# A four-layer graph network on one core: node steps skewed one deeper, attention's division moved behind the turn, the node's own last product moved to the closing stage

## The chip, the cores and the metric

The kernel runs on one core of a Trainium2 chip. The metric is the time of one execution on the device, in microseconds (us). A node stands for a row of 128 numbers; everything is fp32 but for a few small tables.

## The reference, cut to what matters

12,500 nodes and 200,000 edges, sorted by destination, go through four layers; after each comes x = layernorm(x + layer(x)).

```
layer 0: segment_sum(w_e * (x W + b)[src], dst)          # out: sums per node
layer 1: relu(msg) summed per node, then x@W_res + relu([x, sum] @ W_upd + b)
layer 2: attention of 4 heads of 32 columns:
         out = segment_sum(v * exp(score - max)) / segment_sum(exp(score - max)); out + x@Wr + br
layer 3: h = x @ weight[-1] + bias[-1] + segment_max over edges of (x @ weight[rel] + bias[rel])[src]
```

## The kernel before, in words

Nodes are padded to 98 blocks of 128 (`NB`, `P`), in 14 steps of 7 blocks (`STEPS`, `STEP`). Four edge phases alternate with four node phases: prologue, edges 0, node phase 1, edges 1, node phase 2, edges 2 (attention), node phase 3, edges 3 (maximum), node phase 4. They do not overlap: each phase ends with all its DMAs landed, its semaphores cleared and a barrier of all engines.

`node_phase` is written once for all four. A step loads seven blocks of the layer's input and, in phase 1, the four partial sums (`ins`); adds what the edge phase has summed (`acc`, kept in SBUF feature by node, so it needs a product or a transpose on TensorE: `aggregate`, into `agg_ps`); takes mean and variance per node (bn_stats, bn_aggr, `mv`); the root on ScalarE (`dev`), its reciprocal and the shift on VectorE (`inv`, `shift`); scales the rows on ScalarE (`xh`); turns them on TensorE (`turn`, `tr_ps`), copies the turned rows on ScalarE (`xT`); multiplies them with the next layer's weights side by side (`multiply`, `w`, `cat` columns, into the slots `mm_ps`); adds the bias on VectorE (`add_bias`) into `res_out`, part of it into `tab`. GpSimd scatters the result rows to a table in DRAM, one indirect DMA a block, and SP stores the rest (`stores`). In phase 4 there is no product: the scaled rows themselves are scattered to the output.

The order of work is written out by hand. `in_steps(eng, stages)` runs for s = -lead ... 13 each stage for step s + lead. Before the change the leads are: SP load 3, store 0; TensorE multiply 0, aggregate 2, turn 1; ScalarE root, scaling and copy of one step together 1; VectorE add_bias 0, in phase 3 `ratios` 2, `normalise` 1 (phase 1: normalise first); GpSimd scatter 0. Inputs, scaled and turned rows and results have two buffers each; statistics have one. In phase 3 `ratios` divides numerator by denominator (`acc[:, 0]`, `acc[:, 1]`) over all 896 columns while they still lie feature by node, where each head's denominator is repeated in 32 partitions; the quotient is then transposed. Phase 3's product has 640 columns: four edge types and the node's own (`own`, identity added to its weights so that x is contained), which goes to `own3` in DRAM, is loaded in phase 4 and added to the maxima.

The edge phases work in quads of four tiles of 128 edges, 392 quads in all. GpSimd gathers rows by an indirect DMA per tile (`Gathered`, two groups of 16 tiles), up to eight quads ahead of TensorE. `edges_sum1` starts with the load of a table of all nodes (`tab`, 6,272 KB) and then asks for the indices of the first group; `edges_max3` starts on VectorE with a memset of `acc` and only then computes the first indices.

## Time and profile before

| what | value |
|---|---|
| median of 3 runs | 10494.84 us (10492.33 to 10508.22) |
| the profiled execution, its own time | 10510.06 us |
| its span, first to last instruction | 10508.3 us |
| mean granted TensorE clock | 0.821 |
| TensorE / VectorE / ScalarE / GpSimd busy | 64% / 49% / 33% / 72% |
| DMA | 1150.33 MB, mean 109 GB/s |

The busy shares are means over phases with different limits, so they say little on one of them; what a phase waits for is read from the order of time inside it. Starts are in us from the span's start. A timeline row is: start, duration, engine, line, operation, output <- input, shape, count, and in brackets the idle time of the engine before it and what ended it. "issue" is time in which the engine waited for nothing that the profile shows. A row of a windows view has the window, its length, then the busy us (and count) of TensorE, its weight loads, VectorE, ScalarE and GpSimd, then granted clock, DMA share and GB/s. The granted clock is a share of full speed; 0.50 and 1.00 are its two levels. The end of the chain that ended last is phase 4's scatters, one after the other.

### The profile page before, as it was taken

The page shows a single profiled execution, that of the slowest core. Times are in us where ns is not written, and L with a number is a line of the kernel's source. Part 1 is how long each engine was busy: PE and PEld are TensorE (multiplying, and loading weights), DVE is VectorE, ACT ScalarE, POOL GpSimd, SP SyncE. Part 2 cuts the span into 40 slices and gives each one's busy share as a digit, 9 for nine tenths or more (in the row PEclk, how much of TensorE's full clock was granted, in tenths as well). Part 3 has the DMA queues.
Part 4 walks back from the last instruction along what each step waited for, and adds up shares of the span by engine and source line. Part 5 has one row for each costly group of instructions (what it writes and reads, how often), then busy time and mean ns, then how long its engine had stood idle before and what let it go on. Part 6 is the DMA issues. An engine that isn't in the chain of part 4 may idle for free. (4 is left out here: it accounts for less than half of the span.)

```text
span 10508.3 us, 186491 instructions
## 1 busy us (share of the span) xinstructions
PE 6738.4 (64%) x44080; PEld 5814.6 (55%) x44080; DVE 5113.5 (49%) x10177; ACT 3432.7 (33%) x11766; POOL 7513.8 (72%) x6864
## 2 busy tenths in 40 slices
PE   1355555555554699999996577777775455555553
PEld 1244444444442488888883477777773255555553
DVE  3344444444444533333334677878785533333333
ACT  0122222222221244444442355555552133333333
POOL 5688888888886577777772577777772277777776
PEclk6677777777776899999997899999997677777776
DMA  6444444444446644444443466666663222222222
GB/s 191 73 54 54 54 54 54 54 52 54 54 54 134 194 132 131 132 135 132 133 132 107 134 180 177 180 179 180 180 179 92 94 80 80 80 80 80 80 80 80
DMA packets 1050246, 1150.33 MB, mean 109 GB/s; under 512 B 309721, under 2 KB 788124, under 8 KB 1049856
## 3 DMA queue, kind: packets, MB, share of 16 engines
q0 software_dynamic: 429632, 591.51, 28.9%
q1 hardware_dynamic: 568870, 531.76, 16.7%
q10 hardware_dynamic: 51648, 25.96, 0.9%
q8 instruction: 38, 0.62, 0.0%
q14 instruction: 58, 0.48, 0.0%
HBM read 820.56 MB, written 328.04 MB: 109 GB/s over the span
## 5 line engine op out<-in xcount | busy, mean ns | idle before, releaser
L436 POOL DMA_INDIRECT acc<-edge_sums,edge_ix x1568 | 2421.9, 1545 | 535.0 <-issue 290.7
L803 POOL DMA_INDIRECT edge_rows<-kv,edge_ix x1568 | 1534.5, 979 | 526.4 <-issue 452.2
L803 POOL DMA_INDIRECT edge_rows<-a,edge_ix x1568 | 1483.1, 946 | 510.0 <-issue 464.2
L803 POOL DMA_INDIRECT edge_rows<-types,edge_ix x1568 | 1483.0, 946 | 502.9 <-issue 471.1
L476 PE MATMUL edge_sum_psum<-edge_weighted,edge_equal 128*128 128x128 f32 x3136 | 512.5, 316 | 1362.8 <-ACT edge_weighted L492 1362.8
L476 PEld LDWEIGHTS edge_sum_psum<-edge_weighted,edge_equal 128*128 128x128 f32 x3136 | 465.4, 228 | 1378.2 <-issue 1378.2
L947 DVE TENSOR_TENSOR edge_spread<-edge_rel,edge_place_psum 128x512 f32<-128x512 bf16 x784 | 503.6, 684 | 1230.4 <-PE edge_msg_psum L891 1221.6
L465 PE MATMUL edge_row_psum<-edge_tab,edge_spread 128*128 x6272 | 920.8, 307 | 0.0
L465 PEld LDWEIGHTS edge_row_psum<-edge_tab,edge_spread 128*128 128x128 f32 x6272 | 843.2, 216 | 109.2 <-issue 109.2
L888 PEld LDWEIGHTS edge_msg_psum<-rows_tab,edge_spread 128*128 128x128 f32 x6272 | 777.7, 195 | 193.5 <-issue 193.5
L1017 PE MATMUL edge_in_psum<-keep_ident,edge_rows 128*128 128x128 f32 x1568 | 332.2, 348 | 853.6 <-DMA edge_rows<-types,edge_ix 851.6
L1085 DVE TENSOR_TENSOR edge_hot<-edge_place_psum,edge_last 128x512 f32<-128x512 f32 x392 | 271.2, 692 | 1217.9 <-PE edge_red_psum L1036 1206.3
L1195 PE MATMUL edge_q_psum<-rows_tab,edge_spread 128*128 x6272 | 801.1, 283 | 95.8 <-DVE edge_spread L1295 49.0
L1195 PEld LDWEIGHTS edge_q_psum<-rows_tab,edge_spread 128*128 128x128 f32 x6272 | 757.0, 197 | 110.1 <-issue 110.1
L500 ACT COPY edge_sums<-edge_sum_psum 128x512 f32<-128x512 f32 x392 | 234.1, 597 | 1760.6 <-DMA acc<-edge_sums,edge_ix 1696.0
L888 PE MATMUL edge_msg_psum<-rows_tab,edge_spread 128*128 x6272 | 777.7, 278 | 0.0
L1017 PEld LDWEIGHTS edge_in_psum<-keep_ident,edge_rows 128*128 128x128 f32 x1568 | 210.8, 171 | 944.2 <-DMA edge_rows<-types,edge_ix 735.5
L492 ACT ACTIVATE edge_weighted<-edge_row_psum,edge_w 128x128 f32<-128x128 f32 x1568 | 453.6, 384 | 670.1 <-PE edge_row_psum L465 668.5
L1227 PE MATMUL edge_red_psum<-edge_hot,edge_val 128*128 128x128 f32 x3136 | 452.1, 289 | 331.5 <-ACT edge_wide L1255 223.6
L1274 ACT ACTIVATE edge_first<-edge_red_psum,edge_fade 128x2 f32<-128x2 f32 x1568 | 419.4, 267 | 687.1 <-PE edge_red_psum L1227 647.6
L1227 PEld LDWEIGHTS edge_red_psum<-edge_hot,edge_val 128*128 128x128 f32 x3136 | 392.7, 196 | 388.1 <-ACT sums_acc L1277 258.0
L1036 PE MATMUL edge_red_psum<-edge_hot,edge_back 128*128 128x128 f32 x3136 | 596.9, 355 | 0.0
(184 smaller groups left out, 13455.2 us busy)
## 6 DMA issues: line engine op xcount, KB each, us to landing
edge_rel<-rel SPq DMA_DIRECT2D x196, 512.0 KB
hot<-edge_hot SPq DMA_DIRECT2D x392, 256.0 KB
edge_hot<-hot SPq DMA_DIRECT2D x392, 256.0 KB
edge_rel<-rel SPq DMA_DIRECT2D x392, 128.0 KB
edge_far<-far SPq DMA_DIRECT2D x98, 512.0 KB
acc<-pro_zero ACTq DMA_DIRECT2D x56, 448.0 KB
acc<-edge_sums,edge_ix POOLq DMA_INDIRECT x1568
node_in<-acc SPq DMA_DIRECT2D x56, 448.0 KB
```

What stands on the lines that cost most here:

```text
L436: pool.indirect_dma_start(out=t[f"acc{e % ACCS}"][:, :], out_offset=bass.IndirectOffsetOnAxis(ap=ix[:, h, e:e + 1], axis=0), in_=sums[:, h ...
L465: mm = pe.matmul(row_ps[j % 2][:, c * D:(c + 1) * D], spread[:, h, half, e * P:(e + 1) * P], rows, start=half == 0, stop=half == 1)
L476: mm = pe.matmul(sum_ps[j % 2][:, c * D:(c + 1) * D], equal[:, j % 2, c, :], weighted[:, j % 2, c, :], start=True, stop=True)
L492: ins = act.activation(weighted[:, j % 2, c, :], row_ps[j % 2][:, c * D:(c + 1) * D], ACT.Copy, scale=w[:, h, e:e + 1])
L803: pool.indirect_dma_start(out=self.rows[:, h, e, :], out_offset=None, in_=table[:, :], in_offset=bass.IndirectOffsetOnAxis(ap=self.ix[:, h ...
L888: pe.matmul(ps[:, c * D:(c + 1) * D], spread[:, j % 2, half, c * P:(c + 1) * P], rows, start=False, stop=False)
L947: ins = v.tensor_tensor(spread[:, j % 2, half, :], rel[:, h, j * QE:(j + 1) * QE], place_ps[:, P + half:P + half + 1].broadcast_to([P, QE] ...
L1017: mm = pe.transpose(in_ps[j % 2][:, c * P:(c + 1) * P], g.rows[:, h, j * QUAD + c, :], keep.ident[:, :])
L1036: mm = pe.matmul(red_ps[j % 2][:, c * P:(c + 1) * P], back[:, j % 2, c * P:(c + 1) * P], hot[:, j % 2, c * P:(c + 1) * P], start=True, sto ...
L1195: mm = pe.matmul(q_ps[j % 2][:, c * D:(c + 1) * D], spread[:, j % 2, half, c * P:(c + 1) * P], rows, start=half == 0, stop=half == 1)
L1227: mm = pe.matmul(red_ps[j % 2][:, i * QE + c * P:i * QE + (c + 1) * P], rows[:, c * P:(c + 1) * P], hot[:, j % 2, c * P:(c + 1) * P], star ...
L1274: act.activation(first[:, j % 2, c, :], red[:, :, c, 0], ACT.Copy, scale=fade[:, h, 1, e:e + 1]).then_inc(first_made, 1)
```

## The change

Node phases: the root, the scaling, the moments and the shifts become stages of their own. Leads are now: SP load 4, store 0, in phase 3 `store_turned` 1; TensorE multiply 0, turn 1, aggregate 3; ScalarE root 2, copy_turned 1, scaled 2 (phase 4: 2 and 1); VectorE moments 2, add_bias 0, shifts 2 (phase 4: 2 and 1). Statistics get two buffers. GpSimd waits for each block's add, not for the step's seven. The slots for products are 6, 2 and 4 in phases 1, 2 and 3, each of 512 columns. Phase 3 transposes numerators undivided, turns four columns of the denominators by a product with every 32nd column of the identity, and divides per head on VectorE, from PSUM. Its product loses the node's own 128 columns; instead the turned rows `xT` are stored (`x3T`), and phase 4 loads them and makes that product itself, accumulating the maxima through the identity in the same PSUM group. The weights for it (`own3`) are loaded in `edges_max3`. Edge phase 1 asks for indices ahead of the table; edge phase 3 computes the first indices ahead of the memset.

```diff
-            in_steps(sp, [(load, 3)] + ([(store, 0)] if stores else []))
+            in_steps(sp, [(load, 4)] + ([(store, 0)] if stores else []) + ([(store_turned, 1)] if layer == 3 else []))
...
+            slots = {1: 6, 2: 2, 3: 4}[layer]
...
             def scatter(n, h, k):
-                if cat:
-                    pool_wait(pool, mm_used, STEP * (n + 1))
...
                 for b in range(STEP):
                     e = n * STEP + b
+                    if cat:
+                        pool_wait(pool, mm_used, e + 1)
...
                     if layer == 3:
-                        mm = pe.transpose(ps, ratio[:, h, b * P:(b + 1) * P], keep.ident[:, :])
+                        pe.transpose(ps, acc[:, 0, e * P:(e + 1) * P], keep.ident[:, :])
+                        mm = pe.matmul(agg_ps[n % agg_bufs][:, STEP * P + b * HEADS:STEP * P + (b + 1) * HEADS], acc[:, 1, e * P:(e + 1) * P], keep.ident[:, 0:P:HC], start=True, stop=True)
                     if layer == 4:
-                        mm = pe.transpose(ps, acc[:, 0, e * P:(e + 1) * P], keep.ident[:, :])
+                        pe.matmul(ps, ownT[:, h, b * P:(b + 1) * P], own3.w[:, :], start=True, stop=False)
+                        mm = pe.matmul(ps, acc[:, 0, e * P:(e + 1) * P], keep.ident[:, :], start=False, stop=True)
...
-                    for c in range(0, cat, 512):
-                        mm = pe.matmul(slot[:, c:min(cat, c + 512)], rows, w[:, c:min(cat, c + 512)], start=True, stop=True)
+                    if any_yet(STEP * n + b - slots + 1):
+                        pe.wait_ge(mm_used, STEP * n + b - slots + 1)
+                    pe.matmul(slot_of(n, b)[:, :], xT[:, h, b * P:(b + 1) * P], w[:, :], start=True, stop=True).then_inc(mm_made, 1)
...
-            in_steps(pe, ([(multiply, 0)] if cat else []) + ([(aggregate, 2)] if acc is not None else []) + ([(turn, 1)] if cat else []))
+            in_steps(pe, ([(multiply, 0), (turn, 1)] if cat else []) + ([(aggregate, 3)] if acc is not None else []))
...
-            in_steps(act, [(root_and_copy, 1)])
+            in_steps(act, [(root, 2), (copy_turned, 1), (scaled, 2)] if cat else [(root, 2), (scaled, 1)])
...
-            def ratios(n, h, k):
-                den, num = acc[:, 1, n * STEP * P:(n + 1) * STEP * P], acc[:, 0, n * STEP * P:(n + 1) * STEP * P]
-                after(v.tensor_scalar(den, den, 1.0, None, ALU.max))
-                after(v.reciprocal(den, den))
-                if n >= 2:
-                    v.wait_ge(agg_made, free(n))
-                v.tensor_tensor(ratio[:, h, :], num, den, ALU.mult).then_inc(ratio_made, 1)
...
+                    if layer == 3:
+                        after(v.tensor_scalar(rest[:, :], agg_ps[n % agg_bufs][:, STEP * P:STEP * (P + HEADS)], 1.0, None, ALU.max))
+                        after(v.reciprocal(rest[:, :], rest[:, :]))
+                        v.tensor_tensor(ratio[:, :].rearrange("p (s c) -> p s c", c=HC), agg_ps[n % agg_bufs][:, 0:STEP * P].rearrange("p (s c) -> p s c", c=HC), rest[:, :].unsqueeze(2).broadcast_to([P, STEP * HEADS, HC]), ALU.mult).then_inc(agg_used, 1)
+                        v.wait_ge(agg_used, made(n))
+                        after(v.tensor_tensor(z, z, ratio[:, :].rearrange("p (b f) -> p b f", f=D), ALU.add))
...
-            in_steps(v, ([(add_bias, 0)] if cat and layer != 1 else []) + ([(ratios, 2)] if layer == 3 else []) + [(normalise, 1)] + ([(add_bias, 0)] if layer == 1 else []))
+            in_steps(v, [(moments, 2)] + ([(add_bias, 0), (shifts, 2)] if cat else [(shifts, 1)]))
...
 (edges_sum1, SP)
-            sp.dma_start(tab[:, 0:NB, :], t["ranked1"][:, 0:D].rearrange("(b p) f -> p b f", p=P)).then_inc(tab_in, 16)
...
             def load_ix(n, h, k):
                 g.load_indices(sp, a["src_pt"], n, h, k)
+                if isinstance(n, int) and n == 0:
+                    sp.dma_start(w_dist[:, :], a["w_dist"]).then_inc(consts_in, 16)
+                    sp.dma_start(place_row[:, :], a["place_row"]).then_inc(consts_in, 16)
+                    sp.dma_start(tab[:, 0:NB, :], t["ranked1"][:, 0:D].rearrange("(b p) f -> p b f", p=P)).then_inc(tab_in, 16)
...
 (edges_max3, VectorE)
-            v.memset(acc[:, 0, :], 0.0).then_inc(cleared, 1)
...
                 v.scalar_tensor_tensor(g.ix[:, h, :], src[:, h, :], float(RELS), typ[:, h, :], ALU.mult, ALU.add).then_inc(ix_made, 1)
+                if isinstance(n, int) and n == 0:
+                    v.memset(acc[:, 0, :], 0.0).then_inc(cleared, 1)
+                    v.wait_ge(place_made, 1)
+                    v.tensor_tensor(own3.w[:, :], own3.w[:, :], keep.ident[:, :], ALU.add)
```

## Rows read from the trace of the kernel before

**Rows 1.** Tile views of the four scatters: duration min/median/max in ns, first and last start.
```profile
L642 POOL DMA_INDIRECT ranked<-node_out,keep_newid x98: 959/963/1820, 3345.4 to 3534.3; - x98
...
L642 POOL DMA_INDIRECT kv<-node_out,keep_oldid x98: 957/963/988, 5575.9 to 5849.4; - x98
...
L642 POOL DMA_INDIRECT types<-node_out,keep_oldid x98: 957/963/1204, 8000.6 to 8360.3; - x98
...
L642 POOL DMA_INDIRECT out<-node_xh,keep_oldid x98: 955/962/987, 10374.4 to 10497.2; - x98
```

**Rows 2.** Order of time, two steps of phase 2: start and duration in us.
```profile
5551.32 5.51 PE L663 MATMUL node_agg_psum<-node_wupd,sums_acc 128*128 128x128 f32 x28 [9.20 <-DVE node_w L719]
...
5587.90 0.29 DVE L773 TENSOR_TENSOR rows_tab<-node_mm_psum,node_bias 128x128 f32<-128x128 f32 x1 [7.75 <-PE node_mm_psum L686]
...
5589.60 0.29 DVE L773 TENSOR_TENSOR rows_tab<-node_mm_psum,node_bias 128x128 f32<-128x128 f32 x1 [0.95 <-PE node_mm_psum L686]
...
5594.47 1.72 PE L663 MATMUL node_agg_psum<-node_wupd,sums_acc 128*128 128x128 f32 x14
...
5594.67 0.29 DVE L773 TENSOR_TENSOR rows_tab<-node_mm_psum,node_bias 128x128 f32<-128x128 f32 x1 [0.36 <-PE node_mm_psum L686]
...
5595.34 1.08 DVE L747 TENSOR_TENSOR node_in<-node_in,node_agg_psum 128x896 f32<-128x896 f32 x1
...
5599.77 0.30 ACT L695 ACTIVATE node_dev<-node_mv,keep_eps 128x7 f32<-128x7 f32 x1 [14.04 <-DVE node_mv L758]
...
5603.40 1.76 PE L675 MATMUL node_tr_psum<-keep_ident,node_xh 128*128 128x128 f32 x7 [7.20 <-ACT node_xh L703]
```

**Rows 3.** Order of time, one step of phase 3.
```profile
8027.97 5.75 DVE L732 RECIPROCAL sums_acc<-sums_acc 128x896 f32<-128x896 f32 x1
```

**Rows 4.** Tile view of the products' adds, all phases.
```profile
L774 DVE TENSOR_TENSOR node_out<-node_mm_psum,node_bias x294: 546/692/826, 3336.7 to 8350.8; 128x512 f32<-128x512 f32 x49, 128x384 f32<-128x384 f32 x49, 128x640 f32<-128x640 f32 x49
```

**Rows 5.** Phase 1: order of time; windows with granted clock, DMA share, GB/s last.
```profile
3424.34 1.89 DVE L774 TENSOR_TENSOR node_out<-node_mm_psum,node_bias 128x512 f32<-128x512 f32 x3
...
3431.13 4.46 DVE L742 TENSOR_TENSOR node_in<-node_in 128x896 f32<-128x896 f32 x4
...
3433.00:3435.00 2.00, 2.00 (x5) 0.57 (x3) 1.93 (x3) 0.00 (x0) 1.39 (x3) 1.00 1.15 346
...
3439.00:3441.00 2.00, 1.76 (x3) 0.80 (x4) 1.39 (x3) 2.00 (x7) 1.43 (x2) 0.64 0.42 160
```

**Rows 6.** Phase 1's start: the first loads and the first sum.
```profile
3310.55 0.43 SPq L620 DMA_DIRECT2D node_in<-in_x  x1
...
3321.49 4.47 DVE L742 TENSOR_TENSOR node_in<-node_in 128x896 f32<-128x896 f32 x4 [6.42 <-DMA node_in<-acc]
```

**Rows 7.** Edge phase 1's start.
```profile
3545.77 0.37 SPq L826 DMA_DIRECT2D rows_tab<-ranked  x1
...
3567.34 0.99 POOL L803 DMA_INDIRECT edge_rows<-a,edge_ix  x1 [32.09 <-DMA edge_ix<-in_src_pt]
```

**Rows 8.** Edge phase 1: waits (us, times, longest); a window as above.
```profile
POOL edge_rows L803 <- issue: 464.2, 1522, 0.3
...
4500.00:4600.00 100.00, 98.67 (x689) 83.29 (x688) 38.15 (x61) 44.48 (x181) 75.61 (x81) 1.00 0.50 133
```

**Rows 9.** Edge phase 3's start.
```profile
8374.65 10.62 DVE L1066 MEMSET sums_acc<- 128x12672 f32 x1 [23.00 <-DMA edge_typ<-in_typ_pt]
...
8386.36 0.99 POOL L803 DMA_INDIRECT edge_rows<-types,edge_ix  x1 [25.06 <-DVE edge_ix L1076]
```

**Rows 10.** Edge phase 2's start.
```profile
5862.13 0.58 SPq L793 DMA_DIRECT2D edge_ix<-in_src_pt  x1
...
5863.64 10.62 DVE L1284 MEMSET sums_acc<- 128x12672 f32 x1 [2.61 <-issue]
...
5864.85 0.99 POOL L803 DMA_INDIRECT edge_rows<-kv,edge_ix  x1 [14.44 <-DMA edge_ix<-in_src_pt]
```

**Rows 11.** The chain that ended last, start of phase 4.
```profile
10363.31 3.41 DMA node_in<-own
```

More of the change, by code:

```diff
@@ L571, in node_phase @@
         m = Memory(nc, ctx, f"node{layer}")
[L572 removed]
+        xin = [m.sb(f"in{i}", [P, 2, STEP, D]) for i in range(max(1, len(ins)))]
+        loads = max(1, len(ins))
         xh = m.sb("xh", [P, 2, STEP, D])
[L574 to L575 removed]
+        stats, mv = m.sb("stats", [P, STEP, 6]), m.sb("mv", [P, 2, STEP, 2])
+        dev, inv, shift = (m.sb(x, [P, 2, STEP]) for x in ("dev", "inv", "shift"))
         if layer == 2:
@@ L578, in node_phase @@
         if layer == 3:
-            ratio = m.sb("ratio", [P, 2, STEP * P])
+            ratio, rest = m.sb("ratio", [P, STEP * P]), m.sb("rest", [P, STEP * HEADS])
+        if layer == 4:
+            ownT = m.sb("ownT", [P, 2, STEP * P])
         if cat:
@@ L657, in aggregate @@
                     pe.wait_ge(agg_used, n - agg_bufs + 1)
-                if layer == 3:
-                    pe.wait_ge(ratio_made, made(n))
+                if layer == 4:
+                    pe.wait_ge(in_landed[h], landed(k, 1))
                 for b in range(STEP):
@@ L702, in root_and_copy @@
                 for b in range(STEP):
-                    rows = act.activation(xh[:, h, b, :], xin[0][:, h, b, :], ACT.Identity, scale=inv[:, b:b + 1], bias=shift[:, b:b + 1])
+                    rows = act.activation(xh[:, h, b, :], xin[0][:, h, b, :], ACT.Identity, scale=inv[:, h, b:b + 1], bias=shift[:, h, b:b + 1])
                 rows.then_inc(xh_made, 1)
-                if cat:
-                    act.wait_ge(tr_made, made(n))
-                    if n >= 2:
-                        act.wait_ge(mm_made, STEP * free(n))
-                    act.copy(xT[:, h, :], tr_ps[:, 0:STEP * P]).then_inc(xT_made, 1)
-            in_steps(act, [(root_and_copy, 1)])
+            in_steps(act, [(root, 2), (copy_turned, 1), (scaled, 2)] if cat else [(root, 2), (scaled, 1)])
         @block.vector
@@ L958, in _, with edges_max3 @@
             pipelined(v, [(spreads, -1), (hots, 0)])
-def edges_max3(nc, a, t, keep, acc):
+def edges_max3(nc, a, t, keep, acc, own3):
     with ExitStack() as ctx:
@@ L1065, in _ @@
         def _(v):
-            v.memset(acc[:, 0, :], 0.0).then_inc(cleared, 1)
-            v.memset(run[:, 1, QE - 1:QE], 0.0).then_inc(cleared, 1)
-            v.wait_ge(place_made, 1)
-            v.wait_ge(cleared, 2)
+            v.memset(run[:, 1, QE - 1:QE], 0.0).then_inc(run_cleared, 1)
+            v.wait_ge(run_cleared, 1)
             def indices(n, h, k):
@@ L1383, in build @@
             t[f"acc{k}"] = dram(f"acc{k}", (NP + P, D))
-        for name in ("a1", "own2", "own3"):
+        for name in ("a1", "own2"):
             t[name] = dram(name, (NP, D))
+        t["x3T"] = dram("x3T", (P, NP))
         t["ranked1"], t["kv"], t["types"] = dram("ranked1", (NP, 3 * D)), dram("kv", (NP, 2 * D)), dram("types", (NP, RELS * D))
@@ L1405, in build @@
             node_phase(nc, a, t, keep, 3, out, acc)
-            edges_max3(nc, a, t, keep, acc)
-            node_phase(nc, a, t, keep, 4, out, acc)
+            own3, m = Keep(), Memory(nc, ranked, "own3")
+            own3.w, own3.bias = m.sb("w", [P, D]), m.sb("bias", [P, D])
+            edges_max3(nc, a, t, keep, acc, own3)
+            node_phase(nc, a, t, keep, 4, out, acc, own3=own3)
 def constants():
```

115 lines of the change are left out of this document (63 added, 52 removed).

## The prediction

> **What bounds the kernel now.** I read the four scatters of the node phases first [rows 1]: their first and last starts frame each phase. With the last burst of seven taken off (six spacings of 1.27 us, since a scatter takes 0.96 us and the next follows 0.30 us later), a step of seven blocks takes (3534.3 - 7.6 - 3345.4) / 13 = 13.9 us in phase 1, 20.5 us in phase 2, 27.1 us in phase 3 and 8.9 us in phase 4. Seven scatters need 7 x 1.27 = 8.9 us, so only phase 4 runs at GpSimd's pace. Beyond that floor the other three hold about 5, 11.6 and 18.2 us a step, 14 times each.
>
> Then the order of time inside a step of phase 2 [rows 2]. VectorE adds the sums at 5595.34, its moments are done when ScalarE takes the root at 5599.77 (4.43 us), TensorE gets the scaled rows only at 5603.40 and has by then stood idle 7.2 us; VectorE in turn stood idle 7.75 us before the first add of a product, at 5587.90. One step's chain (moments, root, scale, turn, copy, product, add) is walked nearly end to end before the next one starts: the phase is bound by latency, not by an engine. In phase 3 VectorE also carries a reciprocal of 896 columns, 5.75 us a step [rows 3]. Phase 1 has its adds already hidden behind the product slots: three adds go back to back in 1.89 us (0.6 us apart), and four input sums take 4.46 us [rows 5]. The two edge phases whose start is edited run at GpSimd's gathers, whose idle time is its own issue, while TensorE is 98.7% busy at a granted clock of 1.00 [rows 8].
>
> **The change part by part.** Notation: a phase after the change ends at F + 11P + 26.7. F is the start of its first scatter, P its period while a step still has later moments to take (gaps 0 to 10), and 26.7 are the last two gaps and the last burst, three times 8.9 us, when VectorE has only adds left and GpSimd paces.
>
> *Phase 2.* The new order on VectorE is moments(s+2), adds(s), shifts(s+2); on TensorE multiply(s), turn(s+1), aggregate(s+3). ScalarE's chain now lies beside other work. What still closes a loop: two product slots, so the seventh product waits for the fifth add, and behind it turn and aggregate must finish before VectorE's next moments. Moments 4.43 us. Adds: 0.29 + 0.55 us a block [rows 2, 4]; from the second block to the seventh the trace has five spacings of 1.01 us in lockstep with two slots (5589.60 to 5594.67) [rows 2], so about 0.84 + 6 x 1.0 = 6.8 us. After the fifth add: product 0.95, turn about half of the cold 1.76 us plus its start, 1.3, aggregate 1.72 and its start, 2.1, hand-over 0.2: 4.6 us, against 2.0 us for the last two adds. So P = 4.43 + 4.8 + 4.6 = 13.8 us if the clock stays up. TensorE still pauses about 4 us while VectorE takes moments, and after such a pause in phase 1 the window from 3439 to 3441, in which the products resume, has a granted clock of 0.64, partly the lower of its two levels (1.2 GHz of 2.4), where 3433 to 3435 had 1.00 [rows 5]: at the lower level a product takes 1.70 us (5587.90 to 5589.60) rather than 0.86. Two products cold add 1.5 us: 15.3. I take P = 14.8, nearer the cold restart since it is what the trace does after each pause. F: the first scatter waits for one add instead of seven (6.8 us less), but moments(2) come ahead (4.4 more): 5575.9 - 2.6 = 5573.3. End: 5573.3 + 162.8 + 26.7 = 5762.8 against 5849.4 + 0.96 = 5850.4: **-88 us**. Bounds: P 13.8 (-99) and, TensorE cold throughout (7 x 1.70, 1.8, 2.75 from the cold 5.51 us for two aggregates [rows 2], 1 of hand-overs), P 17.5 (-58).
>
> *Phase 3.* Gone: the maximum and the 5.75 us reciprocal over 896 columns, the fifth block of products, the store of own3. New on VectorE per step: a maximum over 28 columns, a reciprocal over 28 (28/896 of 5.75 us and a start, an estimate of 0.3) [rows 3], a product of 896 columns and one more add, 1.1 us each like the sum at 5595.34. Moments become 4.43 + 0.5 = 5.0 us. Adds are 512 columns, 0.69 us [rows 4], 0.6 apart when ready. TensorE: four slots, so product seven waits for the third add. Aggregate keeps its seven transposes (like the turn, 0.25 us each cold) and gets seven products of four moving columns, which the trace does not show: bounded below by nothing and above by a full 128-column product of phase 2, two records, 0.25 us warm and 0.39 cold [rows 2]. I take the upper end, since the weights are loaded whatever is streamed: 2.5 us warm and 4.5 cold. Count from the moments' start: first add 5.1, the four slots are filled by then; products 5 to 7 go on from 5.9 to 8.5; turn to 9.9, aggregate to 12.8, hand-over 13.0. So P is 13.0 warm; a cold restart adds 1.7 to the products and 0.6 behind them: 15.3. TensorE's pause is here only 2.6 us, for which there is no row, so I take P = 14.3, between the two. F: two ratio rounds of 7.4 us go (14.9), 6.8 for waiting on one add, the moments(2) and a slower first aggregate add 10.7: 8000.6 - 11.0 = 7989.6. End 8173.6 against 8361.3: **-188 us**. Bounds: 13.0 (-202); TensorE cold throughout 7 x 1.70 + 1.8 + 4.9 + 1.5 = 20.1 (-124). The store of the turned rows is one more wait on SP and for the copy two steps on and moves as much as own3's store did.
>
> *Phase 1.* VectorE needs 6.7 (4.46 + 4.43 - 2.17) + 4.3 + 0.6 = 11.6 us. A step moves 4,032 KB (five loads, the a1 store, the scatters), and at the 346 GB/s seen with every queue full [rows 5] that is 12.0 us. The new order also shrinks the room for the loads: they start when the scaled rows are made, at a step's end, and are wanted one period later. The first such group took 3310.55 to 3321.49, 10.9 us [rows 6]; with 14.8 us of moments, adds and scaling in the loop, P = (L + 14.8) / 2 is 12.9 for L = 11 and 14 for 13 (scatters beside them). I take 13.0, bounds 12.0 and 14.0. F: the second loads' landing and moments(2) ahead of the first adds, +4: 3349.4. End 3519.1 against 3535.3: **-16 us** (-27 to -5).
>
> *Starts of the edge phases.* In edge phase 1 the first gather at 3567.34 waited for indices asked for behind the table's load of 3545.77 [rows 7]. Asked first, they should land as in edge phase 2, where the gather follows SP's issue by 2.7 us [rows 10]: 3548.6, 18.7 earlier, less about 1 at the second group's indices, which stay behind the table. TensorE can't start before the table lands and gets a backlog of some 12 us; idle for 1.3% of the phase's 1,976 us [rows 8] it has 26 us to work it off. **-18 us**. In edge phase 3 the gather at 8386.36 waited for the memset of 10.62 us begun at 8374.65, which is now behind the indices [rows 9]: **-11 us**. Both gathers then run beside that memset. In edge phase 2 they already do: the gather at 5864.85 is issued in 0.99 us under the same memset [rows 10]. So no delay is charged.
>
> The Trainium skill, in "SBUF — State Buffer", section "SBUF: two separate sides", says that VectorE in a two-port mode keeps GpSimd from writing descriptors until the instruction ends. If it held here for the memset, some 10 us of the first start and all 11 of the other would be lost, and the sum would be 10205; rows 10 show that it does not hold for this memset.
>
> *Phase 4.* Seven transposes become fourteen fp32 products a step, 28 records: 3.4 us warm, 5.5 cold [rows 2], and they wait for a load. Under GpSimd's 8.9 us a step they cost nothing; without that cover, up to 4 us a step. The fill is exposed: load 3.4 us as before [rows 11], aggregate 5.5, then another aggregate and moments(1) before the first scaled rows, because moments lead by two steps and shifts by one. **+10 us** (7 to 12).
>
> **Sum:** -16 - 88 - 188 - 18 - 11 + 10 = -311 us (unrounded terms -310.5). The profiled execution took 10510.06 us itself (span 10508.3) and becomes 10199.6; it lies 15 us above the median of the runs, so against 10494.8 I predict 10184.
>
> **Rivals.**
> - *TensorE becomes the bound at the lower clock* in phases 2 and 3: -58 and -124, others as above, 10278 us. For it: each pause is followed by a low granted clock [rows 5], and the pauses stay. Against it: once refilled it comes back within some 4 us. The Trainium skill, "TensorE: Matmul & The Clock Gate", section "A second HAM failure mode: psum-queue depth-cycling", warns of just such small pauses between groups; by that rule the time is this rival's. Chance 0.16.
> - *The deeper skew gives nothing by itself*, some new wait closing the old chain, and only the reciprocal (11 to 13 steps of about 7 us) and the starts pay: 10494.8 - 90 - 29 + 10 = 10386. Against it: the last wait of the chain in rows 2 is ScalarE's, and no later stage of that step needs it. Chance 0.04.
> - *Slower:* the edge phases leave the gathers' pace, because TensorE, 98.7% busy in edge phase 1 [rows 8], can't work off the deeper backlog. It decides from 311 / 784 quads = 0.40 us a quad (5.4 instead of 5.0). At clock 1.00 there is no row for it. 10505 or more; chance 0.03.
> - Forecast as summed, 10150 to 10235: 0.70. Better than every chosen period (all lower bounds give 10144): 0.05. No change: 0.02.
>
> **Range.** The lower bounds of all terms give 10144; the upper end takes in the cold rival. 10140 to 10285 leaves out the two rivals that end above. A change within 0.2% (21 us) could not be told from none. Faster 0.95, same 0.02, slower 0.03.
>
> **What would show it.** Phase 2's scatters should span about 190 us (273 before), phase 3's about 185 (360), phase 1's 170 (189), with the period read from the first adds; VectorE's idle time before the first add gone, replaced by one of 2 to 4 us before the moments, released by the aggregate; first gathers 3 us after the phase's start; no 5.75 us reciprocal; phase 4's first scatter 22 us after the last copy instead of 12. Wrong would be: aggregate of phase 3 above 5 us, VectorE waiting for loads in phase 1 at every step, gathers longer than 0.96 us under the memset, or a quad of edge phase 1 above 5.02 us.

## The result, and the profile after

The changed kernel takes **10157.62 us**, median of 4 runs (10154.86 to 10170.29), against 10496.78, median of 4 runs of the kernel before beside it (10492.33 to 10508.22): ratio 0.9678, 95% interval 0.9661 to 0.9694. That is 339 us less; 311 were forecast (10184). The profiled execution took 10156.16 us itself, span 10154.4, which is 353.9 us below the span before.

Where it came from is read off the first load that SP issues in each phase. The last two columns give a second profile of the kernel before, and the kernels described below in which that phase is coded as in the changed one.

| phase | before | after | difference | forecast | before, again | others, after's code |
|---|---|---|---|---|---|---|
| ahead of node phase 1 | 3309.7 | 3313.4 | +3.7 | 0 | 3313.4 | 3307.2 to 3311.4 |
| node phase 1 | 236.1 | 219.7 | -16.4 | -16 | 234.6 | 216.3 to 220.8 |
| edge phase 1 | 1999.9 | 1984.6 | -15.2 | -18 | 1996.2 | 1980.6 to 1984.8 |
| node phase 2 | 315.2 | 220.4 | -94.9 | -88 | 315.1 | 220.4 to 221.9 |
| edge phase 2 | 2097.9 | 2076.6 | -21.4 | 0 | 2094.7 | 2074.7 to 2092.3 |
| node phase 3 | 413.1 | 201.3 | -211.8 | -188 | 415.4 | 200.0 to 203.3 |
| edge phase 3 | 1991.4 | 1984.8 | -6.6 | -11 | 1987.3 | 1984.4 to 1988.5 |
| node phase 4 | 145.0 | 153.7 | +8.7 | +10 | 144.8 | 152.4 to 154.1 |

Edge phase 2 has the same code in both. It took 2074.7 to 2092.3 us in the changed kernel and its variants, median 2089.4, so some 13 of its 21 us are this execution's own, like the 3.7 us ahead of node phase 1; the first experiment takes up the rest.

The tile views of the four scatters (duration min/median/max in ns, first and last start) answer [rows 1]:
```profile
L645 POOL DMA_INDIRECT ranked<-node_out,keep_newid x98: 954/960/1822, 3353.4 to 3521.6; - x98
...
L645 POOL DMA_INDIRECT kv<-node_out,keep_oldid x98: 954/960/986, 5545.2 to 5726.6; - x98
...
L645 POOL DMA_INDIRECT types<-node_out,keep_oldid x98: 955/960/1017, 7844.5 to 8004.4; - x98
...
L645 POOL DMA_INDIRECT out<-node_xh,keep_oldid x98: 954/958/983, 10020.8 to 10143.3; - x98
```
With the last burst off, as for the kernel before, the mean step is (181.4 - 7.6) / 13 = 13.4 us in phase 2 (20.5 before) and 11.7 us in phase 3 (27.1). With three steps at GpSimd's pace taken off the end, as the prediction counts it, the period P is (181.4 + 0.96 - 26.7) / 11 = 14.15 us and 12.2 us; in phase 1 it is 12.95 us. Phase 4 stays at 8.8 us a step. Below, "mean step" is always the first of these measures and "period" the second.

One step of phase 2 in order of time, answering [rows 2]:
```profile
5571.73 0.26 DVE L789 TENSOR_TENSOR rows_tab<-node_mm_psum,node_bias 128x128 f32<-128x128 f32 x1
...
5572.51 6.51 PE L688 MATMUL node_mm_psum<-node_w,node_xT 128*128 128x512 f32 x10 [3.49 <-DVE node_out L790]
...
5574.59 0.29 DVE L789 TENSOR_TENSOR rows_tab<-node_mm_psum,node_bias 128x128 f32<-128x128 f32 x1 [1.47 <-PE node_mm_psum L688]
...
5577.08 0.29 DVE L789 TENSOR_TENSOR rows_tab<-node_mm_psum,node_bias 128x128 f32<-128x128 f32 x1
...
5578.86 0.93 PE L680 MATMUL node_tr_psum<-keep_ident,node_xh 128*128 128x128 f32 x7
...
5579.62 1.73 PE L666 MATMUL node_agg_psum<-node_wupd,sums_acc 128*128 128x128 f32 x14
...
5581.45 1.09 DVE L749 TENSOR_TENSOR node_in<-node_in,node_agg_psum 128x896 f32<-128x896 f32 x1 [1.34 <-PE node_agg_psum L666]
...
5585.78 0.26 DVE L789 TENSOR_TENSOR rows_tab<-node_mm_psum,node_bias 128x128 f32<-128x128 f32 x1
```
The loop that the prediction named is there: products, turn, aggregate, and only then VectorE's next moments, with an idle 1.34 us that the aggregate releases. The 7.75 us in front of the first add are gone; the old chain through ScalarE no longer closes anything. TensorE pauses 3.49 us in each step, and after the pause the products come at the slower pace: the adds that follow them begin 1.64 us apart (5574.59, 5576.23), then 0.85 (5577.08).

Phase 3, two successive steps; they are of two kinds:
```profile
7904.59 4.29 DVE L790 TENSOR_TENSOR node_out<-node_mm_psum,node_bias 128x512 f32<-128x512 f32 x7
7905.30 2.84 PE L688 MATMUL node_mm_psum<-node_w,node_xT 128*128 128x512 f32 x6 [2.20 <-DVE node_out L790]
7907.98 0.93 PE L680 MATMUL node_tr_psum<-keep_ident,node_xh 128*128 128x128 f32 x7
...
7911.19 0.33 DVE L753 RECIPROCAL node_rest<-node_rest 128x28 f32<-128x28 f32 x1
...
7915.87 3.05 DVE L790 TENSOR_TENSOR node_out<-node_mm_psum,node_bias 128x512 f32<-128x512 f32 x5
...
7919.50 0.69 DVE L790 TENSOR_TENSOR node_out<-node_mm_psum,node_bias 128x512 f32<-128x512 f32 x1 [0.58 <-PE node_mm_psum L688]
...
7923.95 0.19 DVE L752 TENSOR_SCALAR node_rest<-node_agg_psum 128x28 f32<-128x28 f32 x1 [1.79 <-PE node_agg_psum L669]
...
7928.86 4.28 DVE L790 TENSOR_TENSOR node_out<-node_mm_psum,node_bias 128x512 f32<-128x512 f32 x7
```
From 7904.59 the seven adds go through in one row and the next step begins 11.28 us later; from 7915.87 VectorE waits for the last products and the next step begins 12.99 us later. Of the nine spacings between 7854.36 and 7966.11 three are of the first kind and six of the second. The only work between the two kinds that differs is products 5 to 7, which are 1.7 us slower after TensorE's pause of 2.2 us. The granted clock (eighth number from the left, before the DMA share and the GB/s) of phases 1 to 4 as a whole:
```profile
3353.00:3523.00 170.00, 110.51 (x275) 51.14 (x273) 132.17 (x319) 48.19 (x108) 102.93 (x98) 0.83 0.86 285
5546.00:5725.00 179.00, 136.54 (x435) 65.81 (x433) 119.63 (x392) 47.47 (x108) 91.27 (x96) 0.88 0.47 155
7845.00:8003.00 158.00, 127.59 (x508) 70.14 (x506) 114.66 (x317) 47.48 (x108) 91.89 (x96) 0.92 0.63 225
10021.00:10143.00 122.00, 48.56 (x280) 46.64 (x280) 40.01 (x206) 39.99 (x103) 92.73 (x97) 0.69 0.26 86
```
The same stretches of the kernel before had 0.85 in phase 1, 0.74 in phase 2, 0.68 in phase 3 and 0.50 in phase 4. In phases 2 and 3 TensorE, with shorter pauses, spends more of its time at the higher of its two levels. Part of the gain should come from there; no run measures how much.

Phase 1's waits of VectorE (us in total, times, longest):
```profile
DVE node_in L743 <- DMA node_in<-acc: 25.1, 6, 5.0
DVE node_out L790 <- PE node_mm_psum L688: 5.2, 12, 2.3
```
Before, VectorE waited there 35.8 us for products and never for a load.

Edge phase 1's start, answering [rows 7]; three gathers and the load that the third of them waited for:
```profile
3533.06 0.35 SPq L809 DMA_DIRECT2D edge_ix<-in_src_pt  x1
...
3535.77 0.99 POOL L819 DMA_INDIRECT edge_rows<-a,edge_ix  x1 [13.18 <-DMA edge_ix<-in_src_pt]
...
3560.03 0.94 POOL L819 DMA_INDIRECT edge_rows<-a,edge_ix  x1 [4.54 <-DMA edge_ix<-in_src_pt]
...
3578.10 0.35 SPq L809 DMA_DIRECT2D edge_ix<-in_src_pt  x1
...
3581.72 0.94 POOL L819 DMA_INDIRECT edge_rows<-a,edge_ix  x1 [2.01 <-DMA edge_ix<-in_src_pt]
```
The first gather follows the phase's start by 2.7 us (21.6 before). But part of the 18.9 us is given back, at the first gathers of the second and third group: they wait 4.54 and 2.01 us where the others wait 0.30, 5.95 us more.

Edge phase 3's start, answering [rows 9]:
```profile
8020.75 0.80 PE L1028 MATMUL edge_place_psum<-edge_place_row,keep_ident 128*128 128x128 f32 x2 [21.76 <-DMA own_bias<-in_b]
8020.87 10.62 DVE L1095 MEMSET sums_acc<- 128x12672 f32 x1 [2.59 <-issue]
8021.63 0.94 POOL L819 DMA_INDIRECT edge_rows<-types,edge_ix  x1 [0.31 <-issue]
8022.87 9.57 POOL L819 DMA_INDIRECT edge_rows<-types,edge_ix  x1 [0.30 <-issue]
8031.40 0.23 DVE L1097 TENSOR_TENSOR own_w<-own_w,keep_ident 128x128 f32<-128x128 f32 x1
```
This is the row that the prediction excluded. One gather takes 9.57 us instead of 0.94, from 8022.87 to 0.8 us after the end (8031.63) of the small add that follows the memset. In edge phase 1 the gathers run at 0.94 us each under the same memset (3535.90 for 10.62 us), so the memset alone does not do it.

Phase 4's start, answering [rows 11]:
```profile
10004.36 0.80 PE L671 MATMUL node_agg_psum<-own_w,node_ownT 128*128 128x128 f32 x2 [5.99 <-DMA node_ownT<-x3T]
...
10010.42 1.09 DVE L760 TENSOR_TENSOR node_in<-node_agg_psum,own_bias 128x896 f32<-128x896 f32 x1 [15.51 <-PE node_agg_psum L672]
...
10020.78 0.98 POOL L645 DMA_INDIRECT out<-node_xh,keep_oldid  x1 [35.76 <-ACT node_xh L716]
```
The load took 3.6 us, the first sums 6.1 us with their products at the slower pace, and another 10.4 us pass to the first scatter: 20.0 us after the phase's start, 11.1 before.

### The profile page after: what moved, and what is told of

It reads as the page before. It is cut to its first block and busy times, and to the rows that moved or that the text cites. A ratio compares the mean times of both kernels' runs of the same rounds, so it can differ in the third digit from the quotient of the medians.

```text
span 10154.4 us, 187362 instructions
## 1 busy us (share of the span) xinstructions
PE 6705.6 (66%) x44374; PEld 5816.4 (57%) x44374; DVE 4996.9 (49%) x10177; ACT 3427.6 (34%) x11766; POOL 7504.6 (74%) x6864
```

## Experiments

Of the kernels below all but the last three differ from the changed kernel by one edit; lengths of phases are measured as in the table.

Times of whole kernels compare less well than phases. The kernel before had a median of 10496.1 us when timed beside four of them (the skew undone, the aggregate first, both groups' indices, the wait behind the memset), as beside the changed kernel (10496.8), but 10502.9 or 10503.0 beside the rest. So for the rest a difference of medians from the changed kernel reads some 6 us too high. By their ratios to the kernel before, VectorE's old work costs 105 us, the table first 16; the early loads save 26, the unit matrix from PSUM 10, and the last three kernels 70, 72 and 84. Each of these ratios is uncertain by 14 to 19 us, so a small effect is read from its phase.

**The kernel before, again.**

> The kernel before, profiled once more, to tell the change's own gain from the drift of phases that it does not touch. Edge phase 2 has the same code in both kernels and took 2097.9 us before and 2076.6 after, while seven kernels made from the changed one took 2086.5 to 2090.8. If those 21 us are drift, edge phase 2 comes out near 2089 here. If the change shortens the phase from outside (what precedes it), it stays near 2098.

Its profile gave 2094.7 us for edge phase 2, beside 2097.9; time 10503.29. That lies between the two values expected and nearer to 2098, so this run does not show that the 21 us are drift. The same code gave 2074.7 to 2092.3 in twelve profiles of the changed kernel and its variants, ten of them 2086.5 to 2092.3. The changed kernel's own 2076.6 lies 13 us below their median of 2089.4, and that much is drift. The other 7 us, up to the 2096.4 that the two profiles of the kernel before have on average, may belong to the change, since both lie above all twelve; what would cause them was not tried. In the sum below nothing is put down to it.

**The skew undone, all else kept.**
```
in_steps(sp,  [(load, 3)] ...  [(store_turned, 1)])
in_steps(pe,  [(multiply, 0), (aggregate, 2), (turn, 1)])
in_steps(act, [(root, 1), (scaled, 1), (copy_turned, 1)])
in_steps(v,   [(add_bias, 0), (moments, 1), (shifts, 1)])   # phase 1: add_bias last
```


> The node steps go back to leads of one (loads 3 ahead, aggregate 2, moments, root, scale and turn 1, in the order of the kernel before), while the division per head, the moved product, the finer scatters and the starts of the edge phases stay. Theory (the skew carries phase 2 and a good part of phase 3): phase 2's period goes back to about 20.4 us and phase 3's to about 20 us, phase 1 to 13.9 us, together some 190 us over the changed kernel, near 10350 us. Rival (the division and the wait for one add instead of seven carry it): phase 2 and 3 lengthen by under 3 us a step, near 10230 us.

10333.66 us (2 runs, 10332.34 and 10334.98), 176 above the changed kernel. The scatters of phases 2 and 3:
```profile
L645 POOL DMA_INDIRECT kv<-node_out,keep_oldid x98: 954/960/1067, 5511.8 to 5785.4; - x98
...
L645 POOL DMA_INDIRECT types<-node_out,keep_oldid x98: 954/960/1138, 7911.7 to 8184.9; - x98
```
The mean step is 20.5 us in phase 2, that of the kernel before to a tenth (phase 307.9 us, 87.5 more than with the skew), and 20.4 us in phase 3 (309.4, 108 more). Finer scatters do nothing for phase 2's step; they start its first scatter 7.3 us earlier (23.0 us after the phase's start, 30.2 before). The forecast of the theory holds in both. What neither foresaw is phase 1: 199.8 us, 20 *less* than with the skew. There VectorE waits 1.7 us for loads instead of 25.1, and 5.6 us for products where the kernel before has 35.8. So what helps phase 1 should be the finer product slots and scatters; they were not undone.

**VectorE's old work put back into phase 3's loop.**
```
+ after(v.tensor_scalar(full[:, :], acc[:, 1, n * STEP * P:(n + 1) * STEP * P], 1.0, None, ALU.max))
+ after(v.reciprocal(full[:, :], full[:, :]))
```


> The changed kernel with VectorE's old work put back in phase 3: in each step's moments it also takes the maximum and the reciprocal of 896 columns of the head sums, 1.2 us and 5.75 us, into a spare tile that nothing reads. Theory (VectorE's moments stand in the loop of phase 3, so what they lose or gain is lost or gained whole): the period rises from 11.7 to about 18.6 us (13 steps), phase 3 by about 95 us, near 10252 us. Rival (the skewed loop has room for it beside TensorE's products): under 40 us.

10274.72 us (2 runs). Phase 3 took 307.7 us, 106 more:
```profile
L645 POOL DMA_INDIRECT types<-node_out,keep_oldid x98: 954/960/1408, 7866.1 to 8116.5; - x98
```
Mean step 18.7 us, 7.0 more than with the short reciprocal; the period, which leaves out the last steps, 20.4 us for 12.2. The added work is less than was expected:
```profile
7955.02 0.63 DVE L752 TENSOR_SCALAR node_full<-sums_acc 128x896 f32<-128x896 f32 x1 [1.86 <-PE node_agg_psum L669]
```
The maximum takes 0.63 us and not 1.2, with the reciprocal of 5.75 us and the gap between them 6.45 us a step, 90 us in 14 steps. So the loss is more than whole. Where the other 16 us come from was not tried; TensorE pauses longer, and the granted clock is 0.77 over the phase's scatters, 0.92 without the added work.

Together with the run before it this splits phase 3: 413.1 us before, 309.4 with all of the change but the skew, 307.7 with the whole change and the old maximum and reciprocal on top, 201.3 with the whole change. The skew is worth 105 to 108 us and the rest 104 to 106, and they add up. The rest is the division, the 128 columns of products that left the phase and the finer scatters; they were not undone one by one, but the old maximum and reciprocal alone cost as much.

**Aggregate ahead of the products.**
```
- in_steps(pe, [(multiply, 0), (turn, 1)] + [(aggregate, 3)])
+ in_steps(pe, [(aggregate, 3)] + [(multiply, 0), (turn, 1)])
```


> TensorE takes the sums of step s+3 ahead of the products of step s in node phases 1 to 3, instead of behind them. Theory (the period of phases 2 and 3 is closed by products, then turn, then aggregate, and VectorE's wait for the last): VectorE's wait before its moments goes, the period falls from 14.15 to about 12.3 us in phase 2 and from 12.2 to about 10.5 us in phase 3, some 20 to 25 us each, near 10115 us in all. Rival (VectorE's own work and the lockstep of two product slots set the period): phase 2 keeps 14.1 and phase 3 12.2 us, same time.

10132.93 us (4 runs, 10126.41 to 10136.18), 25 less. Phase 2 took 196.5 us (-24), period 12.0 as expected:
```profile
L645 POOL DMA_INDIRECT kv<-node_out,keep_oldid x98: 954/960/1547, 5538.1 to 5696.3; - x98
...
L645 POOL DMA_INDIRECT types<-node_out,keep_oldid x98: 954/960/1862, 7824.6 to 7978.2; - x98
```
VectorE's wait for the aggregate (14.6 us in 11 steps) is gone there, so the loop that the prediction counted was the one that held. Phase 3 gained 5.7 us only (195.6), period 11.6 where 10.5 was expected: it has one buffer of sums, and TensorE now waits 19.3 us in 10 steps until VectorE has read it:
```profile
PE node_agg_psum L668 <- DVE node_ratio L754: 19.3, 10, 2.0
```
A wait has taken the place of a wait.

**Phase 1's loads asked for earlier.** The skew is kept.
```
+ if layer == 1:
+     if n >= 2:
+         sp.wait_ge(mv_made, free(n))
+     for (x, c), sb in zip(ins[1:], xin[1:]):
+         sp.dma_start(sb[:, h, :, :], by_step(x[0:NP, c:c + D], n)).then_inc(in_landed[h], 16)
  if n >= 2:
      sp.wait_ge(agg_made if layer == 4 else xh_made, free(n))    # then x alone
```


> Phase 1 of the changed kernel, with the loads of the four sums asked for as soon as the moments two steps before have read their buffers, and the load of x alone waiting for the scaled rows. Theory (the skew takes the loads' time away: VectorE waits 25.1 us for them at six steps, where with leads of one it waits 1.7 us): those waits go to under 5 us and phase 1 ends 12 to 20 us sooner, near 10142 us. Rival (the queues are simply full, 86% of their time, and an earlier request lands no earlier): phase 1 stays within 4 us of 219.7.

10141.43 us (4 runs, 10136.98 to 10147.42), 16 less; phase 1 took 196.3 us, 23.4 less, with:
```profile
DVE node_in L748 <- DMA node_in<-in_x: 1.9, 3, 0.9
...
L650 POOL DMA_INDIRECT ranked<-node_out,keep_newid x98: 954/960/1826, 3345.0 to 3493.2; - x98
```
Mean step 10.8 us instead of 12.35. The queues were not full at 285 GB/s: over the same stretch they move 324 here, and 366 in the 80 us from 3370. What held the loads was the moment at which they could be asked for: the four sums' buffers are read out by the first adds, yet their reload waited for ScalarE's scaled rows, one stage later.

**The table of edge phase 1 first again.**
```
+ sp.dma_start(tab[:, 0:NB, :], ...).then_inc(tab_in, 16)      # ahead of the first indices
```


> The changed kernel with the table's load of edge phase 1 put back ahead of the first indices. Theory (the first gather's wait is lost whole, since GpSimd sets the phase): the first gather starts 21.5 us behind the phase's start instead of 2.7, the waits of 4.5 and 2.0 us at the second and third group go, the phase is 12 to 19 us longer, near 10173 us. Rival (TensorE, which cannot start before the table is there, sets that stretch): the phase stays within 4 us.

10182.74 us (4 runs, 10177.17 to 10188.17), 25 more by the medians and 16 by the ratios; the phase took 1997.3 us, 13 to 17 more than the 1980.6 to 1984.8 of the others. The first gather starts 21.6 us after the phase's start, and no later one waits long:
```profile
3553.56 0.99 POOL L819 DMA_INDIRECT edge_rows<-a,edge_ix  x1 [32.08 <-DMA edge_ix<-in_src_pt]
```
18.9 us earlier less the 5.95 given back is 13: what the order of the queue pays.

**Both first groups' indices ahead of the table.**
```
+ g.load_indices(sp, a["src_pt"], 1, 1, 0)    # beside group 0's; left out at its old place
```


> Edge phase 1: the indices of the second group are asked for beside those of the first, ahead of the table's load, so that no gather waits behind that load. Theory (the waits of 4.54 and 2.01 us at the second and third group's indices are lost time at GpSimd, which sets the phase): edge phase 1 is 4 to 6 us shorter, near 10153 us. Rival (the backlog that TensorE has at that start is what counts, and its idle share has no room): the phase keeps its 1984.6 us.

10157.48 us (5 runs): the same. The phase took 1980.9 us, no better than 1980.6 to 1984.8. The wait at the second group is gone and stands whole at the third:
```profile
3573.02 0.35 SPq L809 DMA_DIRECT2D edge_ix<-in_src_pt  x1
```
```profile
3576.27 0.94 POOL L819 DMA_INDIRECT edge_rows<-a,edge_ix  x1 [6.32 <-DMA edge_ix<-in_src_pt]
```
The third group's indices are issued 45.2 us after the phase's start (45.0 in the changed kernel), because on SP they stand behind the stores of the `hot` tiles, and these wait for quads that TensorE can't begin before the table has landed, some 24 us in. So the theory failed, and by its rival's sign (the phase keeps its time): the waits are lost time, but asking earlier for one group does not remove them. TensorE's late start reaches GpSimd through SP's queue.

**A wait behind the memset of edge phase 3.**
```
  v.memset(acc[:, 0, :], 0.0).then_inc(cleared, 1)
+ v.wait_ge(cleared, 1)
  v.wait_ge(place_made, 1)
  v.tensor_tensor(own3.w[:, :], own3.w[:, :], keep.ident[:, :], ALU.add)
```


> Edge phase 3: VectorE waits for its memset to end before the own weights' add, so that no instruction with two inputs from SBUF stands ready behind the memset. Theory (the 9.57 us gather at 8022.87 is held by the queued add with two SBUF inputs, which takes the port that GpSimd shares with VectorE while the memset still runs): every gather under the memset takes 0.94 to 0.99 us, the fourth included, the phase is about 8.6 us shorter, some 10149 us in all. Rival (the memset itself holds GpSimd): one gather of 9 to 10 us stays and the time is that of the changed kernel, 10158.

The held gather is gone:
```profile
8023.02 0.94 POOL L819 DMA_INDIRECT edge_rows<-types,edge_ix  x1 [0.31 <-issue]
```
All gathers under the memset take 0.94 to 1.00 us and the phase 1977.0 us, 7.8 less. The median is 10157.71 us (5 runs, 10148.86 to 10158.56): the whole kernel's time does not show 8 us. Edge phase 2 alone moves by more between executions, and only of the profiled one (10148.86) are the phases known.

**The same, with the unit matrix read from PSUM.** The add stands ready behind the memset as before.
```
+ pe.matmul(place_ps[:, P:2 * P], keep.ident[:, :], keep.ident[:, :], start=True, stop=True)
- v.tensor_tensor(own3.w[:, :], own3.w[:, :], keep.ident[:, :], ALU.add)
+ v.tensor_tensor(own3.w[:, :], own3.w[:, :], place_ps[:, P:2 * P], ALU.add)
```


> Edge phase 3: the own weights' add still stands queued behind the memset, but takes the unit matrix from PSUM, where one more product puts it, instead of from SBUF. Theory (it is the two SBUF inputs of the queued add that hold GpSimd): all gathers under the memset take 0.94 to 0.99 us, and the phase is 8 us shorter, as with the wait behind the memset. Rival (any instruction ready behind the memset does it): one gather of 9.6 to 10.8 us stays.

```profile
8032.58 10.62 DVE L1096 MEMSET sums_acc<- 128x12672 f32 x1 [2.59 <-issue]
8043.11 0.23 DVE L1098 TENSOR_TENSOR own_w<-own_w,edge_place_psum 128x128 f32<-128x128 f32 x1
```
```profile
8034.59 0.94 POOL L819 DMA_INDIRECT edge_rows<-types,edge_ix  x1 [0.30 <-issue]
```
Again every gather takes 0.94 to 0.99 us, and the phase 1976.1 us (10158.61 us in all, 2 runs). The add is queued behind the memset and begins the moment it ends, exactly as in the changed kernel; only the place of its second input differs. So it is not any instruction behind the memset that holds the gather, but this add with both inputs in SBUF.

The run with the aggregate first adds the third point. There the product that the add waits for came earlier, and the gather behind it was the third, not the fourth:
```profile
7994.62 0.79 PE L1028 MATMUL edge_place_psum<-edge_place_row,keep_ident 128*128 128x128 f32 x2 [23.52 <-DMA own_bias<-in_b]
...
7995.55 10.81 POOL L819 DMA_INDIRECT edge_rows<-types,edge_ix  x1 [0.30 <-issue]
```
The hold begins when the add becomes ready, not when the memset begins. All seven kernels in which the add is queued so agree. In each the third gather starts 0.76 us after the memset. Where the product ends 0.54 to 0.62 us after the memset's start (four kernels), that gather is held, for 10.8 us; where it ends 0.68 to 0.99 us after it (three), the fourth is, for 9.6 us. In the five others (a wait in between, or one input in PSUM) no gather under the memset takes over 1.02 us.

The kernel before had a sign of it, in the longest scatter of phase 1 [rows 1]:
```profile
3434.61 1.82 POOL L642 DMA_INDIRECT ranked<-node_out,keep_newid  x1 [0.30 <-issue]
```
It starts under the four sums of two SBUF inputs that VectorE makes from 3431.13 for 4.46 us [rows 5], 0.11 us after the last of them began. All 12 scatters of that phase that take over 1.1 us, and all 13 in the changed kernel, start while such a sum runs. The later in the sum a scatter starts, the less it is held: in the changed kernel it takes 1.82 us from 0.11 us after the sum's start, 1.39 from 0.53 and 1.17 from 0.75.

**Four edits together**: the wait behind the memset, the aggregate first, leads of one in phase 1 alone, and in phase 4
```
- in_steps(act, [(root, 2), (scaled, 1)]);  in_steps(v, [(moments, 2)] + [(shifts, 1)])
+ in_steps(act, [(root, 2), (scaled, 2)]);  in_steps(v, [(moments, 2), (shifts, 2)])
```


> Four edits together: the wait behind the memset, the sums taken ahead of the products on TensorE in phases 2 and 3, leads of one kept in phase 1 alone, and in phase 4 the shifts and scaled rows two steps ahead beside the moments. If each pays what its own run showed (edge phase 3 -8, phases 2 and 3 -24 and -6, phase 1 -20) and the last takes about 3 us off the fill of phase 4, the kernel runs near 10097 us. Rival (what starts earlier collides with something new, as the table's load at the start of edge phase 1): above 10115 us.

10101.82 us (5 runs, 10083.40 to 10110.97), 56 below the changed kernel. Phase 1 201.6, phase 2 196.9, phase 3 195.7, edge phase 3 1979.2, phase 4 151.1: each part pays what it paid alone, and the last 2.6 us.

**The early loads in place of phase 1's leads of one.**

> The edits that paid, together: the wait behind the memset, the sums ahead of the products on TensorE, the early loads of phase 1 with leads of two kept, and in phase 4 shifts and scaled rows two steps ahead. Where leads of one in phase 1 gave 10102 us, phase 1 took 201.6 us; with the early loads it took 196.3, so 5 us less: near 10097 us.

10093.53 us (5 runs, 10086.11 to 10101.68), ratio to the kernel before 0.9609 (0.9596 to 0.9622). Phase 1 took 196.9 us.

**And four product slots in phase 2.**
```
- slots = {1: 6, 2: 2, 3: 4}[layer];  agg_bufs = 1 if layer == 3 else 2
+ slots = {1: 6, 2: 4, 3: 4}[layer];  agg_bufs = 1 if layer in (2, 3) else 2
```


> The same as the run before it, and phase 2 gets four product slots, with one buffer of sums instead of two. Theory (two slots hold TensorE back for 23.6 us in phase 2, as VectorE must add before the third product): the period falls from 11.6 to about 11 us, phase 2 by 6 to 9 us, near 10089 us. Rival (VectorE's own 10.7 us a step is the floor, or the single buffer makes the sums wait for VectorE): within 3 us.

**10083.36 us** (5 runs, 10078.27 to 10088.66), ratio 0.9598 (0.9585 to 0.9611): the best of all, 74 us below the changed kernel. Phase 2 took 178.8 us, 18.6 less, twice what was expected:
```profile
L650 POOL DMA_INDIRECT kv<-node_out,keep_oldid x98: 957/963/1697, 5521.9 to 5658.6; - x98
...
5589.77 6.17 PE L693 MATMUL node_mm_psum<-node_w,node_xT 128*128 128x512 f32 x14
```
The mean step is (136.7 - 7.6) / 13 = 9.9 us; 10.7 had been taken as VectorE's floor. Seven products run in one row, two records each, in 6.17 us, with no pause in them and none at the slower pace; the single buffer of sums costs TensorE 14.3 us of waits in 10 steps, and VectorE waits for products 4.5 us in all. The medians differ by 10 us and the two profiled executions by 5, as edge phase 2 took 15.7 us more in the second; the 18.6 are the phase's own.

## Why the prediction was right

The time lies in its range and its main mechanism, the latency-bound steps that the skew loosens, is the one that the runs show. One step was wrong and one term too small. By its steps:

- **Latency bound, loosened by the skew: right.** Undoing the skew alone brings phase 2's step back to 20.5 us. The rival by which the skew gives nothing and only the reciprocal pays is refuted for these two phases: the skew is worth 87.5 us in phase 2 and 108 in phase 3.
- **Phase 2, -88: measured -94.9.** The loop (seventh product behind the fifth add, turn, aggregate, hand-over) was the right one, as the run with the aggregate first shows. P was put at 14.8 and is 14.15. The slower pace after the pause was there as charged. But from the end of the fifth add (5577.84) to VectorE's next moments (5581.45) it is 3.6 us where 4.6 were charged: the turn takes 0.93 us and the aggregate 1.73, one behind the other. F was forecast 2.6 us earlier (its terms, 6.8 and 4.4, give 2.4) and came 2.7 earlier (27.5 us after the phase's start against 30.2).
- **Phase 3, -188: measured -211.8.** This is the term of the sum that was mis-sized, by 24 us: P put at 14.3, between 13.0 and 15.3, is 12.2, below the lower of the two. In the step from 7904.59 the next follows after 11.28 us where 13.0 stood: the turn takes 0.93 us for 1.3, the aggregate 2.0 (7908.7 to 7910.7) for 2.5, and each follows the one before it without the start that was charged between them. A restart at the slower pace costs 1.7 us, not 2.3, and falls on two steps of three. The seven products with four moving columns were priced at full 128-column ones, 0.25 us; with the transpose beside it a block takes 0.29 us.
- **Phase 1, -16: measured -16.4**, P 12.95 for 13.0 and F 4.3 us later for 4. The room for the loads was named as what holds; the run with early loads shows it. The runs go one step further than the forecast: the skew as such makes this phase 20 us longer, and the gain of 16 comes from what was changed beside it, which the forecast did not price. Its two floors were too high: VectorE's 11.6 us a step, and the queues' 12.0 at 346 GB/s. With the early loads the mean step is 10.8 us, at 366 GB/s.
- **Edge phase 1, -18: measured -15.2**, 13 to 17 by the run with the table first. The stall charged at 1 us is 4.54, and one of 2.01 behind it was not foreseen. The prediction let TensorE work off its backlog without touching GpSimd; the delay reaches GpSimd through SP's queue.
- **Edge phase 3, -11: measured -6.6. Wrong step:** "no delay is charged" for gathers under the memset. Of 11 us gained at the start 8.6 were lost in one gather. [Rows 10] did show that this memset delays no gather, and that still holds; what they could not show was the change's own add queued behind it. The diff had both: an instruction with two SBUF inputs, and nothing between it and the memset but a wait that ends at once. The Trainium skill, "SBUF — State Buffer", section "Who interferes with whom", has it that a VectorE instruction with both inputs in SBUF contends with a GpSimd instruction that reads SBUF, and one with at most one such input outside the two-port modes does not. The runs agree with both halves (9.57 and 10.81 us with both inputs in SBUF, 0.94 us with one in PSUM). They also show that the hold starts when the add is ready, 10 us before it runs. The rule that the prediction weighed, that of the two-port modes, was the wrong one of that page for this place.
- **Phase 4, +10: measured +8.7**, with load, sums and a second sum ahead of the first scaled rows as written; the scatters keep 8.8 us a step.
- **TensorE cold (0.16): not so.** The granted clock rose to 0.88 and 0.92. The pauses between groups stay at 2.2 and 3.5 us, and after a pause the pace falls, then comes back. That is worth 1.7 us in two steps of three in phase 3, and not the whole of the rival. The Trainium skill, "TensorE: Matmul & The Clock Gate", section "A second HAM failure mode: psum-queue depth-cycling", has the clock swing between its two levels where TensorE idles briefly between groups of products. The trace agrees with that (0.88 and 0.92 are means of the two); the rival's price, the lower level throughout, is more than the section says.
- **Edge phases leave the gathers' pace: not so**; edge phase 1 lost nothing beyond its first three groups.

The profiled spans differ by 354 us where 311 were summed: 24 in phase 3, 7 in phase 2, 21 in an edge phase that nobody changed, and the rest, 9 back, in the two starts, phase 4 and the stretch ahead of node phase 1. The medians differ by 339, since the profiled execution of before lay 13 us above its median.

## What to carry to other kernels

When a pipeline of steps is skewed deeper, ask for each resource on its own when it comes free: here the same reordering that took 195 us out of two phases cost 20 in a third, because a reload waited for the last reader of a group of buffers and not for its own, and a buffer more or less (product slots, sums) decided the rest. Read what stands next in an engine's queue and not only what runs: a small instruction that is ready and waits its turn can hold another engine. And a queue that serves both a stage that starts early and one that starts late passes the late one's delay on to the early one.

## What the runs showed of the hardware

- A VectorE add with both inputs in SBUF, queued and ready behind a memset, holds the next GpSimd gather until the memset and the add are over: 9.57 us (8022.87, the add ready since about 8021.6) and 10.81 us (7995.55). With the wait behind the memset, or with the second input in PSUM, 0.94 us.
- Such an add that runs holds a scatter too: 1.82 us for 0.96 (3434.61 in the kernel before).
- At the faster pace a block's transpose and the two records of its product with four moving columns together come every 0.29 us (seven in 2.0); the two records of phase 2's 128-column product take 0.25 (1.73 / 7).
- After a pause of 2.2 us TensorE went on at its pace in some steps and 1.7 us slower in others, after pauses of the same length. What decides between them was not tried.
- The same code of an edge phase of 2,080 us differed by 18 us between twelve profiles (2074.7 to 2092.3), so a gain of 8 us in another phase is read from that phase and not from the kernel's time.
